# A fused Mamba mixer and top-1 expert layer: a buffer fill and a weight load issued at other places, and three steps of the head given to other engines

## The diff under test

- The fill of the slots is issued by GpSimd in the head, when the rest of x has landed, and no longer after its second step of the first unit.
- The load of the expert weights is issued in the 768 unit at step 1, and no longer in the first unit at step 13.
- The sum `relu + exp-part` of the first delta is made by TensorE (two matmuls by the identity per half, into `Yp`) and no longer by GpSimd; VectorE reads it from there.
- The squares of the images 1 to 3 are made and summed by ScalarE, tile by tile, in two portions of 12, and no longer squared by GpSimd and summed by VectorE.
- GpSimd scales these images by their norm after its first step and no longer before it; ScalarE reads the turned norm of image 1 after four decays and no longer after three.

```diff
--- before.py
+++ after.py
@@ -417,7 +417,7 @@
                         bring_B(v, n + 2)
                     if n == 12 and v + 1 < B:
                         store_rows(v + 1)
-                    if v == 0 and n == 13:
+                    if v == CARRY and n == 1:
                         late()
                     if n == 11 and v:
                         store_residual(v - 1)
@@ -481,6 +481,10 @@
             po.tensor_copy(revc[:, :, :], revi[:, :, :]).then_inc(pool_const, 1)
             pool.wait_ge(pool_const, 1)
 
+            pool.wait_ge(x_rest, 16)
+            pool.wait_ge(fill_done, 2)
+            po.dma_start(slots_dram.rearrange("(k p) r -> p k r", p=P),
+                         fill[:, :].unsqueeze(1).broadcast_to([P, E * ET, ROW])).then_inc(b_sent, 16)
             pool.wait_ge(w_cols, 16 * 3)
             pool.wait_ge(w_in, 16 * 9)
             po.tensor_tensor(cen[:, :], ident[0:C, 0:C], invC[:, :], ALU.subtract).then_inc(w_cen, 1)
@@ -491,13 +495,10 @@
             po.tensor_tensor(sk[:, :], cen[:, :], skcol[0:C, :].broadcast_to([C, C]), ALU.mult).then_inc(w_fold, 1)
 
             rest = fz[:, 1:B].rearrange("p b t c -> p (b t) c")
-            pool.wait_ge(n_xm, 2)
-            po.tensor_tensor(squares[:, T:B * T, :], rest, rest, ALU.mult).then_inc(n_sq, 1)
-            pool.wait_ge(g_rel, 1)
-            pool.wait_ge(f_exp, 2)
-            po.tensor_tensor(trel[:, :], trel[:, :], ex[:, :], ALU.add).then_inc(f_high, 1)
-            pool.wait_ge(n_root, 1)
-            po.tensor_tensor(rest, rest, over(fs[:, 5, T:B * T], C), ALU.mult).then_inc(n_z, 1)
+
+            def scale_rest():
+                pool.wait_ge(n_root, 1)
+                po.tensor_tensor(rest, rest, over(fs[:, 5, T:B * T], C), ALU.mult).then_inc(n_z, 1)
 
             def scan(v, n):
                 k, c = N * v + n, span(v)
@@ -568,10 +569,8 @@
                     if (v, n + 2) in POOLED:
                         drive(v, n + 2)
                     scan(v, n)
-                    if v == 0 and n == 1:
-                        pool.wait_ge(fill_done, 2)
-                        po.dma_start(slots_dram.rearrange("(k p) r -> p k r", p=P),
-                                     fill[:, :].unsqueeze(1).broadcast_to([P, E * ET, ROW])).then_inc(b_sent, 16)
+                    if v == 0 and n == 0:
+                        scale_rest()
 
             def products(p):
                 k, w = N * LAST + 2 * p, slice(p % 2 * 2 * LW, (p % 2 + 1) * 2 * LW)
@@ -815,6 +814,14 @@
             ac.activation(b1c[:, :], M0[:, C:C + 2 * E], ACT.Copy).then_inc(w_ev, 1)
             act.drain()
             ac.activation(aneg[:, :], aneg[:, :], ACT.Copy, scale=-1.0)
+
+            def square_rest(t0, t1):
+                for t in range(t0, t1):
+                    ins = ac.activation(squares[:, t, :], fz[:, t // T, t % T, :], ACT.Square, accum_out=fs[:, 2, t:t + 1])
+                ins.then_inc(n_sq, 1)
+
+            act.wait_ge(n_xm, 2)
+            square_rest(T, T + T * 3 // 2)
             act.drain()
 
             def other_roots():
@@ -822,7 +829,8 @@
                 ac.activation(woT[:, :], M0[:, 128:192], ACT.Copy)
                 ac.activation(ggw[:, :], M0[0:C, 192:192 + E], ACT.Copy)
                 ac.activation(PW[:, :], M0[0:C + 1, 256:256 + C], ACT.Copy).then_inc(w_ready, 1)
-                act.wait_ge(n_var, 2)
+                square_rest(T + T * 3 // 2, B * T)
+                act.wait_ge(n_sq, 3)
                 ac.activation(fs[:, 3, T:B * T], fs[:, 2, T:B * T], ACT.Ln, scale=(1.0 + LN_EPS) / C, bias=in_eps[:, :])
                 act.drain()
                 ac.activation(fs[:, 5, T:B * T], fs[:, 3, T:B * T], ACT.Exp, scale=-0.5).then_inc(n_root, 1)
@@ -842,7 +850,9 @@
                         carry(n - 1)
                     if v and n != 8 and n < 10:
                         back(v - 1, n)
-                    if v + 1 < B:
+                    if v + 1 < B and (v or n):
+                        if not v and n == 1:
+                            front(v + 1, 0)
                         front(v + 1, n)
                     if v and (n == 8 or n >= 10):
                         back(v - 1, n)
@@ -965,6 +975,7 @@
                 k, b = N * v + n, UNITS[v][0]
                 if n == 0:
                     pe.wait_ge(b_yg, v)
+                    pe.wait_ge(f_delta, 1)
                     pe.wait_ge(f_silu, b + 1)
                     for c in pieces(v):
                         te_.matmul(Yp[:, c], diagD[:, :], u[:, b % 2, c], start=True, stop=False,
@@ -1090,6 +1101,12 @@
             pe.wait_ge(f_row, 2)
             te_.transpose(M0[0:C, 0:C], pw[:, :], ident[0:C, 0:C])
             te_.transpose(M0[:, C:C + 2 * E], b1r[:, :], ident[0:2 * E, 0:2 * E]).then_inc(w_tr, 1)
+            pe.wait_ge(g_rel, 1)
+            pe.wait_ge(f_exp, 2)
+            for q in range(2):
+                te_.matmul(Yp[:, HB[q]], idn, trel[:, HB[q]], start=True, stop=False)
+                ins = te_.matmul(Yp[:, HB[q]], idn, ex[:, HB[q]], start=False, stop=True)
+            ins.then_inc(f_high, 1)
             pe.wait_ge(w_fold, 1)
             pe.wait_ge(w_ev, 1)
             te_.matmul(M0[:, 128:192], wo[:, :], cen[:, :], start=True, stop=True)
@@ -1430,12 +1447,10 @@
             ve.copy_predicated(tabs[:, :], small[:, :], te[:, :]).then_inc(f_pick, 1)
             dve.wait_ge(f_pick, 1)
             dve.wait_ge(f_high, 1)
-            ve.tensor_tensor(at(delta, 0), trel[:, :], tabs[:, :], ALU.subtract).then_inc(f_delta, 1)
+            ve.tensor_tensor(at(delta, 0), Yp[:, :], tabs[:, :], ALU.subtract).then_inc(f_delta, 1)
             dve.wait_ge(f_delta, 1)
             dve.wait_ge(g_raw, 2)
             ve.tensor_tensor(Cp[:, :], at(delta, 0), at(u, 0), ALU.mult).then_inc(f_du, 1)
-            dve.wait_ge(n_sq, 2)
-            ve.reduce_sum(fs[:, 2, T:B * T], squares[:, T:B * T, :], X).then_inc(n_var, 1)
 
             for v in range(LAST):
                 dve.wait_ge(f_du, UNITS[v][0] + 1)
```

## The program it belongs to

```python
def _L0_conv_ref(x, ...):                  # called on _ln_c(x)
    x_norm = layer_norm(x_flat, ln_g, ln_b)
    xi, z = split(x_norm @ in_proj_w.T)    # 64 -> 2 x 128 channels
    xs = silu(causal_conv(xi, conv_w) + conv_b)
    dt, Bm, Cm = split(xs @ x_proj_w.T)    # 4, 16 and 16 columns
    delta = softplus(dt @ dt_proj_w.T + dt_proj_b)
    # 16 states per channel, along the 1024 tokens:
    #   h = exp(delta * A) * h + (delta * xs) * B;  y += h * C
    y = (selective_scan(xs, delta, A, Bm, Cm, D) + xs * D) * silu(z)
    y = layer_norm(y @ out_proj_w.T + skip_scale * x_norm)
    return y @ proj_w.T + proj_b

x = x + _L0_conv_ref(_ln_c(x), ...)
t = x.reshape(4, 1024, 64)
t = t + top1_moe(_ln_t(t), ...)            # 8 experts, 640 slots each, 64 -> 256 -> 64
```

## Where the time went without the edit

| what | value |
|---|---|
| time, median of 3 runs | 413.15 us (403.75 to 413.64) |
| the profiled execution: own time, and span of its trace | 404.42 us, 402.7 us |
| TensorE busy | 318.3 us (79%) |
| VectorE (DVE) busy | 308.2 us (77%) |
| GpSimd (POOL) busy | 281.8 us (70%) |
| ScalarE (ACT) busy | 234.2 us (58%) |
| first and last scan of the first four units (L1308) start at | 33.0 and 276.3 us |
| largest DMA issues of the first unit | 2600 KB `slots<-fill`, 512 KB for each row of B or C |

### Profiler output for the unedited kernel

The page is one execution under the profiler, slowest core; times in us unless marked ns, Lnnn a source line. Parts: engine busy times, 40 slices in busy tenths (PEclk is TensorE's granted clock), DMA queues, the critical chain, the costliest instruction groups (busy, mean ns, idle before and its releaser), DMA issues. The chain is left out here.

```text
span 402.7 us, 4350 instructions
## 1 busy us (share of the span) xinstructions
PE 318.3 (79%) x1257; PEld 189.8 (47%) x1257; DVE 308.2 (77%) x360; ACT 234.2 (58%) x519; POOL 281.8 (70%) x201
## 2 busy tenths in 40 slices
PE   7822986768998698898797796797876998899774
PEld 3311432213653353544253363463754667678663
DVE  4799997999999977999994999999981157434521
ACT  5456699415879847688977567375541355234211
POOL 3526847988876797999899699966976043735760
PEclk9965899887999979999989699989995599758955
DMA  5187999999689777669977368999210900000000
GB/s 105 28 299 257 248 282 377 388 239 398 203 317 347 244 253 252 243 210 322 316 257 256 119 190 314 326 387 200 50 30 20 263 6 4 20 7 15 16 1 7
DMA packets 43987, 78.68 MB, mean 195 GB/s; under 512 B 16051, under 2 KB 26094, under 8 KB 43963
## 3 DMA queue, kind: packets, MB, share of 16 engines
q1 hardware_dynamic: 41066, 73.88, 57.5%
q0 software_dynamic: 2896, 4.53, 4.0%
HBM read 72.30 MB, written 7.54 MB: 198 GB/s over the span
## 5 line engine op out<-in xcount | busy, mean ns | idle before, releaser
L509 POOL TENSOR_TENSOR prod<-h,csb 128x1024 f32<-128x1024 f32 (+1 forms) x64 | 143.7, 2250 | 33.1 <-DVE h L1308 14.5
L974 PE MATMUL Yp<-prod,ident 128*128 128x512 f32 (+1 forms) x256 | 127.0, 628 | 27.6 <-POOL prod L509 27.4
L1308 DVE TENSOR_TENSOR_SCAN h<-dA,Bp 128x1024 f32<-128x1024 f32 (+2 forms) x58 | 119.8, 2065 | 6.4 <-ACT dA L692 1.9
L974 PEld LDWEIGHTS Yp<-prod,ident 128*128 128x128 f32 x256 | 49.3, 206 | 88.5 <-issue 44.1
L692 ACT ACTIVATE dA<-delta,aneg 128x1024 f32<-128x1024 f32 (+1 forms) x58 | 63.0, 1095 | 16.3 <-DVE h L1308 12.0
L1267 DVE TENSOR_TENSOR Bp<-Cp,bsb 128x1024 f32<-128x1024 f32 (+1 forms) x58 | 67.7, 1168 | 5.0 <-DMA bsb<-bc_rows 2.7
L605 POOL DMA_INDIRECT out_dram<-dA,csb x30 | 29.9, 998 | 38.8 <-DVE dA L1498 30.8
L548 POOL DMA_INDIRECT slots<-rows_,slot x30 | 30.1, 1003 | 6.4 <-issue 5.1
L1484 DVE TENSOR_TENSOR dA<-Bp,b2s 128x320 f32<-128x320 f32 (+1 forms) x8 | 3.8, 475 | 33.8 <-remote 20.0
L1143 PE MATMUL Cp<-prod,w1s 128*128 128x384 f32 (+1 forms) x64 | 25.5, 515 | 2.3 <-issue 2.1
L885 ACT ACTIVATE bsb<-Yp,b1c 128x256 f32<-128x256 f32 x16 | 7.6, 473 | 27.0 <-remote 14.2
(11 more groups left out here) (289 smaller groups left out, 595.7 us busy)
## 6 DMA issues: line engine op xcount, KB each, us to landing
bsb<-bc_rows SPq DMA_DIRECT2D x48, 512.0 KB, 6.7
csb<-bc_rows SPq DMA_DIRECT2D x48, 512.0 KB, 5.8
bsb<-bc_rows SPq DMA_DIRECT2D x16, 384.0 KB, 6.2
csb<-bc_rows SPq DMA_DIRECT2D x16, 384.0 KB, 6.6
slots<-fill POOLq DMA_DIRECT2D x1, 2600.0 KB
csb<-slots SPq DMA_DIRECT2D x6, 325.0 KB, 6.0
bcs<-bc_rows SPq DMA_DIRECT2D x2, 512.0 KB, 11.4
xs_in<-in_x_dram SPq DMA_DIRECT2D x1, 768.0 KB, 5.4
```

Source lines behind the costliest of these rows:

```text
L509: po.tensor_tensor(prod[:, k % 4, c], h[:, k % 3, c], csb[:, k % CSLOTS, c], ALU.mult).then_inc(s_pP, 1)
L974: ins = te_.matmul(Yp[:, c], idn, prod[:, k % 4, c], start=False, stop=(n == 15), skip_group_check=True)
L1308: ins = ve.tensor_tensor_scan(h[:, k % 3, c], decays, drives, h[:, k % 3, c.start - 1:c.start] if i else 0.0, ALU.mult, ALU.add)
```

## A guess before measuring

VectorE was taken to set the pace up to the third unit's end; 404.4 - 3.3 (head) - 2.7 (row wait) + 1.4 (late decay) gave about 400 us, range 394 to 409, with 0.07 for slower by over 2%.

## Measured

Slower: a run takes 1.6% more time than it did.

The changed kernel is slower: 411.9 us in the median of 26 runs (406.74 to 416.46), against 409.22 us for the kernel before in the same comparison (400.47 to 413.76). The ratio is 1.0155, 95% interval [1.0108, 1.0203]: clearly slower, though whether by 2% stays open. One and the same kernel varies by some 3% from run to run, so a ratio compares only the fast runs of each kernel, those within 1.5% of its quickest; the medians of all runs are 0.7% apart. The profiled execution of before was one of its quicker ones; ratios are therefore used for times, and traces for the order of the work and not for their whole spans. The profiled execution of after took 412.61 us.

What follows compares the result with a forecast made beforehand.

Steps and rivals of the forecast that it cites:

- the base of the sum: The profiled 404.4 us of the kernel before, from which the forecast's gains and costs were counted.
- The gain in the head: Before VectorE's first drive: 2.0 us from the add, 1.74 us reduction gone, squares cost 0 to 1; about 3.3 us saved.
- less up to 1 us if the first row of B comes late: First unit: deduction from the 2.7 us saved by issuing the fill in the head.
- That the fill no longer delays rows near 63 us: First unit: VectorE's one wait for a row of B behind the 2600 KB fill goes, 2.7 us saved.
- That what VectorE gains in the first unit should reach the end: Up to the third unit's end VectorE sets the pace, almost never idle, so its savings should reach the end.
- The cost of the late front: ScalarE, busy 9.59 of 10 us from 60 to 70, may give a decay about the ninth step 1.4 us late.
- The weights cost nothing: The weights' load moves to where the DMA share is 0.53; no cost expected.
- The strongest way to the other side: First rows of B behind the fill take back 3.3 us, weights some 4, late front 4 more; about 409 us.
- a delay by the weights: Part of the strongest way to the other side: the weights hold the rows of the 768 unit for some 4 us.

## Afterwards

### Why the prediction was wrong

The forecast was a gain of about 4.4 us, to 400 us; measured was a loss, 411.9 us in the median and a ratio of 1.0155 [1.0108, 1.0203]. Some 5 of the 12 us between forecast and median come from the base of the sum, a quick execution of 404.4 us where the median of before is 409.22; the sign was wrong by the steps below.

The main cause of the loss is that the norm of image 1 comes late. The scaling of images 1 to 3 was put behind GpSimd's first product, which needs the first scan; the first scan needs a row of B; and the store of the rows of B and C was held up by the fill. ScalarE so reads the norm at 42.53 us, before at 36.44 us, and GpSimd's first operation on the front of image 1 moves from 69.86 to 74.13 us. Moving this one piece of order shows it: with the fill put back in its old place the changed kernel takes 0.9895 [0.9814, 0.9976] of the time of before and reads the norm at 38.16 us; with the scaling just one step later it reads it at 41.64 us and takes 1.0065 [1.0018, 1.0112]. The new order of the norm alone, built into the kernel before, takes 1.0199 [1.0122, 1.0275], part of it by a longer wait for a row behind the fill. The eight traces sort the same way: from its first scan to that of the third unit the second unit takes 71.4 to 72.7 us in the three kernels that read the norm at 41.50 us or later, and 64.6 to 66.9 us in the five that read it at 38.16 us or earlier.

Step by step:

- **The gain in the head, 3.3 us by the forecast, existed.** The 2.72 us operation of VectorE fell to 0.69 us once GpSimd's add no longer ran beside it, and the 1.74 us reduction went; VectorE was ready for its first drive at 28.10 us instead of 31.70. The Trainium skill ("SBUF — State Buffer", Who interferes with whom) says that VectorE and GpSimd share one pair of ports as an exclusive lock, which VectorE takes in its two-port modes, and that the later of the two waits for the whole instruction of the other. The trace agrees: in the kernel before, GpSimd's add held from 21.30 to 23.82 us, and VectorE's operation, begun at 21.65, ended at 24.37, 0.55 us after it.
- **The failed step in the head was "less up to 1 us if the first row of B comes late".** It was 4.49 us, so the head ended 0.9 us worse than before. The 128 KB store took 8.8 us to be reported, before 1.6 us, while the fill kept the DMA engines at a share of about 1 up to 26 us. The forecast looked at when the rows are needed and not at the store that has to land before they can be asked for. With the fill in its old place the store took 1.6 us again and the first scan started at 29.49 us. The Trainium skill ("DMA: Bandwidth & Descriptors", Queues, rings and completion order) says that the increment which reports a DMA lands only after every earlier write of that DMA engine, across its queues. The trace fits that, since the wait ends as the DMA share falls (1.03 from 24 to 26 us, 0.62 from 26 to 28); it doesn't tell it from a plain share of the bandwidth.
- **That the fill no longer delays rows near 63 us was right:** the wait of 2.7 us is gone. The fill alone, moved in the kernel before, costs nothing at the first drive, since there VectorE isn't ready for the first row before 31.59 us.
- **That what VectorE gains in the first unit should reach the end was wrong too.** With the fill alone moved, the second unit starts 3.0 us earlier and the fourth 2.0 us later than before, and the time stays as it was (0.9984 [0.9918, 1.005]). With the fill put back in the changed kernel, the second unit starts 3.2 us earlier and the fourth 0.6 us later. In the third unit VectorE isn't the pace everywhere: it waits 5.27 us for ScalarE in the trace of before, and 6.92 to 6.94 us in six of the seven others. Four adds of TensorE ahead of that wait took 1.98 us in the trace of before and 3.13 to 3.65 us in the six; with the fill alone moved the granted clock from 214 to 216 us was 0.50, in the trace of before 1.00. In the seventh, the norm's order alone, both are as before. There is one trace of each kernel, so whether a longer third unit belongs to the kernels or to the executions isn't shown.
- **The cost of the late front was the step that sank the sum.** It was put at 1.4 us, for one decay near the ninth step. The decays of the first unit did come late, by waits of 0.39 and 1.64 us in the changed kernel. But the larger part came later, by an engine that the sum left out: GpSimd takes its work in fixed order, waited 4.18 us for ScalarE's part of the front with products behind it, was then busy without a break past 103 us, and made the first unit's last product late. VectorE waited 2.70 us for the sum of it and 2.21 us for a decay in the second unit, this one also behind TensorE at its lower clock (below). In all, the second unit took 72.7 us instead of 65.8, so the late front cost 6.9 us by the traces, the clock's part included, and not 1.4. With the norm back at its old place and the fill still in the head, GpSimd waited 0.24 us, both waits were gone, and the ratio was 0.9922 [0.9802, 1.0042], although the first drive still waited 5.08 us.
- **The weights cost nothing that the trace of the changed kernel shows:** VectorE waits for no row in the 768 unit, whose scans take 45.6 to 47.2 us from the first to the last in the five traces with the late load and 45.6 to 46.5 us in the three with the early one. No run put the load back alone.
- **The strongest way to the other side, as the forecast told it, was the way it went** in two of its three parts: the rows behind the fill, and the late front, which with a delay by the weights were to bring about 409 us. Both were seen; that one makes the other, since the norm was chained to the first step, was not.

What stays open is how much of the loss is the granted clock of TensorE. From 108 to 110 us it was 0.50, the lower of its two levels, in the three traces with a late norm, and 1.00 in the five with an early one. In the changed kernel the two groups of matmuls between the reading of the first unit's sum and the late decay took 3.58 and 3.72 us instead of the 2.00 and 1.94 us of before: 3.4 us more, ahead of the wait of 2.21 us. What made the clock fall there isn't shown: in the 12 us ahead of it TensorE had waited 1.65 and 0.33 us for GpSimd's products and 1.08 us for ScalarE, but with the order of the norm put back it waited 1.17, 0.55 and 0.78 us in the same stretch of work, and the clock stayed at 1.00. No run took the clock apart from the lateness.

### What to carry to other kernels

Before work is put behind another step, follow that step back to what releases it, and then follow the moved work forward to every engine that takes its instructions in fixed order: here a norm read 6 us late held up products that stood behind it in GpSimd's order, 30 us later. Before a large DMA is moved into an idle stretch, look there for a small store whose completion is waited for: here it took 8.8 us instead of 1.6. And a gain in a head is worth what the next thing needed allows: here VectorE was ready 3.6 us earlier for a row that it could use only 0.9 us later than before. Follow such a gain to the later stages too: one of 3.0 us was lost in the third unit.

### What was not expected of the hardware

- A 128 KB store from one queue took 8.8, 9.0 and 8.4 us to be reported behind a 2600 KB fill from another queue, in three kernels, and 1.6 us without it in five others.
- The wait that the same fill causes in the middle of the first unit isn't fixed: 2.73 us in the kernel before, 4.28 us with the fill put back in the changed kernel, and 6.34 us where the fill was issued 1.3 us later in the kernel before.
- TensorE stood idle for 15.40 us before the late norm; its granted clock was 0.50, the lower of its two levels (1.2 GHz), from 33 to 50 us. In the kernel before it was 0.50 from 33 to 40 us too, but 0.79 from 40 to 50 us.
